# A scan block: stores moved behind loads on SyncE, two copies moved from VectorE to ScalarE, running sums one pair later

## The chip, the cores and the metric

The kernel runs on one NeuronCore of a Trainium2 chip, as one program: TensorE (PE), VectorE (DVE), ScalarE (ACT), GpSimd (POOL) and SyncE (SP), which issues most of the DMAs. Each engine works through its own instructions in order and waits on semaphores. The metric is the device time of one execution in microseconds; the median of several runs counts.

## The reference

Two layers on an image of 2 x 96 x 48 x 48. The part that the change touches is the selective scan of layer 0, over L = 2304 positions, E = 192 channels, N = 16 states, in K = 4 directions:

```python
dbc = jnp.einsum('bkcl,krc->bkrl', xs, x_proj_w)
dlt, b, c = (dbc[:, :, :R], dbc[:, :, R:R + N], dbc[:, :, R + N:])
dlt = softplus(jnp.einsum('bkrl,kdr->bkdl', dlt, dt_proj_w) + dt_proj_b[None, :, :, None])
dA = dlt[..., None] * A_log[None, :, :, None, :]
phi = jnp.exp(-jnp.cumsum(dA, axis=3))
dbx = dlt[..., None] * jnp.swapaxes(b, 2, 3)[:, :, None] * xs[..., None]
h = phi * jnp.cumsum(dbx / (phi + 1e-12), axis=3)
y = jnp.einsum('bkdln,bknl->bkdl', h, c) + Ds[None, :, :, None]
...
```

After it come a gate, three convolutions, a Fourier mixing layer and a quantized feed-forward; the change leaves them alone.

## The kernel before

The function `scan` cuts each direction into 19 chunks of 122 positions. A *step* is one chunk of one of the two images, so there are 4 x 19 x 2 = 152 steps. Four chunks of both images make a *group*: eight steps, the last group of a direction six, 20 groups in all. `first[g]` is the first step of group g; below, f stands for it.

Every engine runs the same loop `for s_ in range(FROM, UNTIL)`. In step `s_`:

- TensorE fills two PSUM banks in turn (`bank_items`, `fill`): mostly z, the exponents of step s_+2, in six pieces (the last two of step s_+3's first pieces at the end), and for each pair p of states the `triangle`, a matmul that sums over time, two pairs ahead of VectorE. A bank is filled again only when the item before the last one in it has been read (`bank_free`).
- ScalarE works on step s_+2: six `decay` (exponential of z into `phi`), three `guard_log`, three `gain`, which give 1/(phi + eps), and between them `scale_states` for pair 4 of step s_ (so VectorE weighs seven pairs of eight). In even steps `copy_y` follows.
- VectorE does, pair by pair, `weigh(s_, p)` (times phi and C) and `drive(s_ + 1, p)` (gain times B times x). The drive of pair 0 waits for all three gains of its step.
- GpSimd multiplies the states of pair 4 by phi, and adds the pairs up (`halve`, `add_halves`, `add_quads`); in even steps it adds y to the sum. TensorE then sums over states (`sum_states`), in the middle of even steps.
- SyncE loads z's operand for step s_+4 (`load_z`, six DMAs into one of three buffers); it comes from DRAM, where the exponents' parts of the group were stored.

A group is prepared ahead of its first step f: at s_ = f-12 TensorE projects x to dt, B and C (`dbc`) and `copy_dbc` takes them out of PSUM; at f-11 TensorE forms dt and ScalarE takes the softplus (with two table loads), GpSimd then multiplies by x (`times_x`); at f-10 VectorE makes three running sums (`running_sum`, `keep_sums`); at f-9 and f-8 GpSimd splits them into three bf16 parts (`split_first`, `split_rest`, 1464 columns each); SyncE stores the parts (`store_parts`); at f-7 TensorE turns B and C and `copy_bc` takes them out of PSUM. At f-4 the first `load_z` of the group reads the stored parts.

Leads are written as constants: `DBC_LEAD, DT_LEAD, CUM_LEAD, PART_LEAD, BC_LEAD = 12, 11, 10, 9, 7`, and `due(s_, lead)` gives the group, if any, whose f is s_ + lead.

Of the kernel before, what the change touches and what calls it, by code (L numbers as in the profile page):

```python
# [23 lines left out]
ACT = mybir.ActivationFunctionType  # L24
# [8 lines left out]
TILES = 3  # L33
# [41 lines left out]
def link(eng, count, ins):  # L75

    count.inc(ins)
    eng.wait_ge(count.sem, count.n)
# [10 lines left out]
ROWS = 122  # L89
NCH = -(-L // ROWS)  # L90
GCH = 4
GPK = -(-NCH // GCH)
# [10 lines left out]
DBC = B * R + 2 * B * N  # L103
# [197 lines left out]
def scan(nc, d, s):  # L301

    with ExitStack() as ctx:
# [91 lines left out]
        @block.sync  # L395
        def _(sp):
            def load_xi(g):
                k, lo = g // GPK, g % GPK * GW
                lo = L - lo - width[g] if k % 2 else lo
                if g == 1:  # L400
                    sp.wait_ge(s.xi_stored, 16 * TILES)
                if k == 2 and g % GPK == 0:
                    sp.wait_ge(s.turned_stored, 16 * TILES)
                if g > 1:
                    sp.wait_ge(dtx_done, g)
                sp.dma_start(xg[:, :, 0:width[g]], s.xi_dram[k // 2, :, :, lo:lo + width[g]]).then_inc(xg_in, 16)

            def store_parts(g):
                for part in range(3):
                    sp.wait_ge(parts_done, 3 * g + part + 1)  # L410
                    sp.dma_start(s.zc_dram[g, part].rearrange("(u p) c -> p u c", p=EM)[:, :, 0:held[g]],
                                 parts[:, part, :, 0:held[g]]).then_inc(zc_out, 16)

            def load_z(j):
                g, b = group_of(j), j % B
                lo = chunk_of(j) % GCH * ROWS
                sp.wait_ge(zc_out, 48 * (g + 1))
                if j >= ZR:
                    sp.wait_ge(z_mm, ZQ * (j - ZR + 1))
                for i, part in enumerate(TERMS):  # L420
                    src = s.zc_dram[g, part, b * E:(b + 1) * E, lo:lo + ROWS].rearrange("(g e) c -> e g c", e=DE)
                    sp.dma_start(zt[i * DE:(i + 1) * DE, j % ZR, :, 0:ROWS], src).then_inc(z_in[j % ZR], 16)

            load_xi(1)
            for s_ in range(FROM, UNTIL):
                if (g := due(s_, PART_LEAD - 1)) is not None:
                    store_parts(g)
                if real(s_ + 4):
                    load_z(s_ + 4)
                if (g := due(s_, DBC_LEAD + 4)) is not None and g > 1:  # L430
                    load_xi(g)
                    k = g // GPK + 1
                    if g % GPK == 2 and 2 <= k < K:
                        sp.wait_ge(dt_mm, TILES * GPK * (k - 1))
                        sp.dma_start(s.wdt[:, k % 2, :, :], d["wdt"][:, k]).then_inc(wdt_in[k % 2], 16)
            sp.wait_ge(dbc_mm, NG)
            sp.dma_start(s.gate_center[:, :, :], d["e_center"]).then_inc(s.gate_in, 16)
            load_rest = [g for g in range(2, NG) if first[g] - DBC_LEAD - 4 < FROM]
            assert not load_rest
# [96 lines left out]
        def _(act):  # L536
# [42 lines left out]
            def scale_states(j):  # L579
# [7 lines left out]
                                               scale=bc[0:ROWS + 1, group_of(j) % 2, chunk_of(j) % GCH, col:col + 1])  # L587
                ins.then_inc(scaled, 1)

            def copy_y(ci):  # L590
                act.wait_ge(y_mm, ci + 1)
                if ci:
                    act.wait_ge(y_added, ci)
                nc.scalar.activation(stage[:, :], ps_y[:, 0:TILES * ROWS], ACT.Copy).then_inc(y_copied, 1)

            for s_ in range(FROM, UNTIL):
                j = s_ + 2
                if real(j):
                    for q in range(4):
                        decay(j, q)  # L600
                    guard_log(j, 0)
                    decay(j, 4)
                    guard_log(j, 1)
                    if real(s_):
                        scale_states(s_)
                    decay(j, 5)
                    gain(j, 0)
                    guard_log(j, 2)
                    gain(j, 1)
                    gain(j, 2)  # L610
                elif real(s_):
                    scale_states(s_)
                if s_ % 2 == 0 and real(s_ - 2):
                    copy_y((s_ - 2) // 2)
                if (g := due(s_, DT_LEAD)) is not None:
                    softplus(g)

# [133 lines left out]
        def _(dve):  # L751
            v_ = nc.vector
# [31 lines left out]
                                                  by_gd(ps_s[0:ROWS + 1, i % 3, h * E:(h + 1) * E]), ALU.mult, ALU.mult)  # L784
                ins.then_inc(w_done, 1)

            def copy_dbc(g):
                dve.wait_ge(dbc_mm, g + 1)
                if g:
                    dve.wait_ge(dt_mm, TILES * g)  # L790
                    dve.wait_ge(bc_mm, g)
                if width[g] < held[g]:
                    link(dve, pads, v_.memset(dbc[:, width[g]:held[g]], 0.0))
                src = ps_z[0:DBC, at["dbc", g, 0] % 2, 0:width[g]]
                v_.tensor_copy(dbc[:, 0:width[g]], src[:, ::-1] if g // GPK % 2 else src).then_inc(dbc_copied, 1)

            def copy_bc(g):
                n = held[g] // ROWS
                dve.wait_ge(bc_mm, g + 1)
                dve.wait_ge(set_up, 2)  # L800
                if g >= 2:
                    dve.wait_ge(w_done, 7 * first[g - 1])
                    dve.wait_ge(scaled, first[g - 1])
                v_.tensor_copy(bc[0:ROWS, g % 2, 0:n, :],
                               ps_z[0:ROWS, at["bc", g, 0] % 2, 0:n * 64].rearrange("p (c m) -> p c m", m=64)
                               ).then_inc(bc_copied, 1)

            def running_sum(g, u):
                if u == 0:
                    dve.wait_ge(dtx_done, g + 1)  # L810
                    if g:
                        dve.wait_ge(cum_done, g)
                a = dt[:, u, 0:width[g]]
                cum_step.inc(v_.tensor_tensor_scan(a, a, a, 0.0 if g % GPK == 0 else cum_last[:, u:u + 1],  # L814
                                                   ALU.add, ALU.max))
# [5 lines left out]
            for s_ in range(FROM, UNTIL):  # L821
                g = due(s_, CUM_LEAD)
                for p in range(8):
                    if real(s_):
                        weigh(s_, p)
                    if real(s_ + 1):
                        drive(s_ + 1, p)
                    if g is not None and p in (3, 4, 5):
                        running_sum(g, p - 3)
                    if g is not None and p == 7:  # L830
                        keep_sums(g)
                if (g := due(s_, DBC_LEAD)) is not None:
                    copy_dbc(g)
                if (g := due(s_, BC_LEAD)) is not None:
                    copy_bc(g)


def gate(nc, d, s):
# [1066 lines left out]
```

## Time and profile before

| | |
|---|---|
| median of 3 runs | 2652.02 us (2650.82 to 2654.26) |
| profiled execution, own time | 2653.27 us |
| its span in the profile | 2651.4 us |
| mean granted TensorE clock | 0.898 of full speed |

The profile is of one execution. Busy time is the time in which an engine has an instruction in work; idle time in brackets is put down to the work that ended it. "Issue" is a wait for nothing that the profile shows, a DMA's semaphore among them. The granted clock of TensorE is 1.00 at 2.4 GHz and 0.50 at 1.2 GHz.

### The profile page before, as it was taken

Reading aid. Unit: us, or ns where it says so; the run is one execution under the profiler, and the core shown is the slowest. Engines: PE = TensorE matmul, PEld = TensorE weight load, DVE = VectorE, ACT = ScalarE, POOL = GpSimd, SP = SyncE. Lnnn points to the kernel's source line nnn. Section 1 sums busy time; section 2 is a strip of 40 time slices with the busy share of each in tenths; the row PEclk is TensorE's granted clock in tenths of the full one; section 3 lists DMA queues with packets and bytes.
Section 4 is the critical chain, followed back from the end, with each engine's and each line's share of the span. In section 5 each row is a group of like instructions: output and inputs, shape, how many; then the busy total and the mean of one; then the engine's idle time right before and its main releaser. Section 6 shows DMA issues by size and latency. Waiting matters only on the chain. (4 is left out here: it accounts for less than half of the span.)

```text
span 2651.4 us, 31989 instructions
## 1 busy us (share of the span) xinstructions
PE 2133.3 (80%) x8970; PEld 1341.9 (51%) x8970; DVE 2022.7 (76%) x5068; ACT 1886.2 (71%) x2685; POOL 1732.9 (65%) x1539
## 2 busy tenths in 40 slices
PE   6578878878887888787888788788787884689995
PEld 3244544545544545444454444454454442479982
DVE  7388788878878978888888887887894499553336
ACT  2398888878888978888898887887893553423336
POOL 3568888778888878879877887887886184000001
PEclk9689899998989989899898998998998987789996
DMA  2321221132022112212211212212111100102111
GB/s 63 132 57 29 44 51 41 25 53 55 20 53 49 31 35 55 52 20 55 47 34 39 53 27 47 51 25 47 38 27 50 27 0 0 35 0 51 24 42 32
DMA packets 229028, 107.06 MB, mean 40 GB/s; under 512 B 193379, under 2 KB 224923, under 8 KB 227416
## 3 DMA queue, kind: packets, MB, share of 16 engines
q1 hardware_dynamic: 228576, 104.36, 18.1%
q8 instruction: 78, 1.28, 0.2%
q14 instruction: 94, 0.77, 0.1%
q0 software_dynamic: 112, 0.53, 0.1%
q10 hardware_dynamic: 168, 0.12, 0.0%
HBM read 74.74 MB, written 30.21 MB: 40 GB/s over the span
## 5 line engine op out<-in xcount | busy, mean ns | idle before, releaser
L487 PE MATMUL n_ps_s<-s_u,s_tri 123*123 123x384 f32 (+1 forms) x2432 | 1067.4, 536 | 123.3 <-ACT s_u L585 68.5
L770 DVE SCALAR_TENSOR_TENSOR s_u<-s_u,n_bc,n_ps_x 122x192 f32<-122x192 f32 x2432 | 877.6, 406 | 46.9 <-issue 25.6
L782 DVE SCALAR_TENSOR_TENSOR s_u<-s_phi,n_bc,n_ps_s 123x192 f32<-123x192 f32 x2128 | 776.7, 405 | 164.5 <-PE n_ps_s L487 164.0
L677 POOL TENSOR_TENSOR n_half<-s_u 122x384 f32<-122x384 f32 x608 | 632.2, 1046 | 143.0 <-DVE s_u L782 126.2
L559 ACT ACTIVATE s_phi<-n_ps_z 123x512 f32<-123x512 f32 x912 | 532.2, 603 | 261.0 <-PE n_ps_z L455 256.4
L487 PEld LDWEIGHTS n_ps_s<-s_u,s_tri 123*123 123x123 f32 (+1 forms) x2432 | 398.3, 200 | 293.1 <-issue 138.0
L455 PE MATMUL n_ps_z<-n_ad,n_z 96*123 96x256 bf16 x1824 | 382.0, 306 | 195.8 <-issue 124.8
L455 PEld LDWEIGHTS n_ps_z<-n_ad,n_z 96*123 96x123 bf16 x1824 | 255.5, 152 | 540.2 <-issue 313.1
L571 ACT ACTIVATE s_u<-s_phi,s_eps 122x1024 f32<-122x1024 f32 x456 | 524.6, 1150 | 0.0
L576 ACT ACTIVATE s_u<-s_u 122x1024 f32<-122x1024 f32 x456 | 470.3, 1073 | 0.0
L681 POOL TENSOR_TENSOR n_half<-n_half 122x384 f32<-122x384 f32 x304 | 304.6, 1002 | 11.9
L668 POOL TENSOR_TENSOR s_u<-s_u,s_phi 122x384 f32<-122x384 f32 x152 | 162.4, 1068 | 130.0 <-ACT s_u L585 109.5
L1696 POOL TENSOR_TENSOR s_x<-s_x,q_y 96x512 f32<-96x512 f32 x9 | 10.5, 1167 | 361.0 <-ACT q_y L1689 361.0
L515 PEld LDWEIGHTS n_ps_y<-s_ident,n_quad 122*128 122x128 f32 x1216 | 149.3, 194 | 28.6 <-POOL n_quad L689 8.7
L689 POOL TENSOR_TENSOR n_quad<-n_half 122x384 f32<-122x384 f32 x152 | 151.9, 999 | 11.9
L515 PE MATMUL n_ps_y<-s_ident,n_quad 122*128 122x122 f32 x1216 | 149.6, 277 | 7.7 <-POOL n_quad L689 7.7
L1540 ACT ACTIVATE p_v<-p_ps 96x384 f32<-96x384 f32 x48 | 41.8, 870 | 126.2 <-PE p_ps L1461 82.5
L585 ACT ACTIVATE s_u<-n_ps_s,n_bc 123x192 f32<-123x192 f32 x304 | 110.9, 422 | 6.1 <-PE n_ps_s L487 6.1
L1555 DVE COPY p_v<-p_ps 96x384 f32<-96x384 f32 x48 | 41.2, 858 | 89.2 <-PE p_ps L1461 45.2
L471 PE MATMUL n_ps_z<-n_dbc,s_wdt 12*128 12x488 f32 (+1 forms) x120 | 71.1, 705 | 24.9 <-ACT n_dt L547 21.3
L814 DVE TENSOR_TENSOR_SCAN n_dt<-n_dt,n_cum_last 128x488 f32<-128x488 f32 (+1 forms) x48 | 68.5, 1429 | 27.8 <-POOL s_low L640 27.8
L640 POOL TENSOR_TENSOR s_low<-n_dt,n_xg 128x1464 f32<-128x1464 f32 (+1 forms) x19 | 58.9, 3099 | 37.9 <-ACT n_dt L547 37.5
(212 smaller groups left out, 2548.2 us busy)
## 6 DMA issues: line engine op xcount, KB each, us to landing
n_z<-zc_scratch SPq DMA_DIRECT2D x912, 45.8 KB, 2.8
zc_scratch<-n_parts SPq DMA_DIRECT2D x48, 366.0 KB, 3.1
n_xg<-xi_scratch SPq DMA_DIRECT2D x15, 732.0 KB, 5.1
s_tw<-in_tw SPq DMA_DIRECT2D x8, 648.0 KB, 4.7
xi_scratch<-s_phi SPq DMA_DIRECT2D x3, 1152.0 KB, 4.2
xi_scratch<-s_u SPq DMA_DIRECT2D x3, 1152.0 KB, 8.2
p_ti<-in_ti SPq DMA_DIRECT2D x8, 432.0 KB, 3.8
zc_scratch<-n_parts SPq DMA_DIRECT2D x12, 274.5 KB, 2.6
```

Of the source, the lines that this page charges most:

```text
L455: mm = nc.tensor.matmul(ps_z[0:ROWS + 1, i % 2, h * N * DE:(h + 1) * N * DE], zt[:, a % ZR, pos, :], ad[:, a // KSTEPS % 2, gd, :], start= ...
L487: nc.tensor.matmul(ps_s[0:ROWS + 1, i % 3, 0:2 * E], s.tri[0:n, :], xs[0:n, j % B, p * 2 * E:(p + 1) * 2 * E], start=True, stop=True).then ...
L515: mm = nc.tensor.matmul(ps_y[:, t * ROWS:(t + 1) * ROWS], src, unit, start=(a == 0), stop=(a == len(srcs) - 1))
L559: nc.scalar.activation(phi[0:ROWS + 1, j % PR, q * BANK:(q + 1) * BANK], ps_z[0:ROWS + 1, at["z", j, q] % 2, :], ACT.Exp, scale=-1.0).then ...
L571: nc.scalar.activation(gs[0:ROWS, j % 2, wide(h)], phi[0:ROWS, j % PR, wide(h)], ACT.Ln, bias=s.eps[0:ROWS, 1:2]).then_inc(log_done, 1)
L576: nc.scalar.activation(gs[0:ROWS, j % 2, wide(h)], gs[0:ROWS, j % 2, wide(h)], ACT.Exp, scale=-1.0).then_inc(g_done, 1)
L668: p_.tensor_tensor(x, x, state, ALU.mult).then_inc(weighed, 1)
L677: p_.tensor_tensor(half[:, i, :], x[:, 0:2 * E], x[:, 2 * E:4 * E], ALU.add).then_inc(halved, 1)
L681: half_step.inc(p_.tensor_tensor(half[:, i, :], half[:, i, :], half[:, i + 1, :], ALU.add))
L689: p_.tensor_tensor(quad[:, j % B, :, lo:lo + E], two(0), two(2), ALU.add).then_inc(quad_done, 1)
L770: ins = v_.scalar_tensor_tensor(by_gd(xs[0:ROWS, j % B, n * E:(n + 1) * E]), by_state(gs[0:ROWS, j % 2, :], n), scalar(j, ROWS, 0, n), by_ ...
L782: ins = v_.scalar_tensor_tensor(by_gd(xs[0:ROWS + 1, j % B, n * E:(n + 1) * E]), by_state(phi[0:ROWS + 1, j % PR, :], n), scalar(j, ROWS + ...
```

## The change

SyncE's stores of the parts of group g are issued one step later (s_ = f-7 instead of f-8) and, in that step, after the z load. `copy_dbc` and `copy_bc` go from VectorE to ScalarE, where they follow `copy_y` and stand ahead of `softplus` in the loop; they become activations of the kind Copy, and the memset of the padding becomes a Copy scaled by zero. The running sums are made after pairs 4, 5 and 6 instead of 3, 4 and 5.

```diff
             for s_ in range(FROM, UNTIL):
-                if (g := due(s_, PART_LEAD - 1)) is not None:
-                    store_parts(g)
                 if real(s_ + 4):
                     load_z(s_ + 4)
+                if (g := due(s_, PART_LEAD - 2)) is not None:
+                    store_parts(g)
                 if (g := due(s_, DBC_LEAD + 4)) is not None and g > 1:
                     load_xi(g)
...
+            def copy_dbc(g):
+                act.wait_ge(dbc_mm, g + 1)
+                if g:
+                    act.wait_ge(dt_mm, TILES * g)
+                    act.wait_ge(bc_mm, g)
+                if width[g] < held[g]:
+                    link(act, pads, nc.scalar.activation(dbc[:, width[g]:held[g]], s.ident[0:DBC, 0:held[g] - width[g]],
+                                                         ACT.Copy, scale=0.0))
+                src = ps_z[0:DBC, at["dbc", g, 0] % 2, 0:width[g]]
+                nc.scalar.activation(dbc[:, 0:width[g]], src[:, ::-1] if g // GPK % 2 else src, ACT.Copy
+                                     ).then_inc(dbc_copied, 1)
+
+            def copy_bc(g):
+                n = held[g] // ROWS
+                act.wait_ge(bc_mm, g + 1)
+                act.wait_ge(set_up, 2)
+                if g >= 2:
+                    act.wait_ge(w_done, 7 * first[g - 1])
+                    act.wait_ge(scaled, first[g - 1])
+                nc.scalar.activation(bc[0:ROWS, g % 2, 0:n, :],
+                                     ps_z[0:ROWS, at["bc", g, 0] % 2, 0:n * 64].rearrange("p (c m) -> p c m", m=64),
+                                     ACT.Copy).then_inc(bc_copied, 1)
...
                     copy_y((s_ - 2) // 2)
+                if (g := due(s_, DBC_LEAD)) is not None:
+                    copy_dbc(g)
+                if (g := due(s_, BC_LEAD)) is not None:
+                    copy_bc(g)
                 if (g := due(s_, DT_LEAD)) is not None:
                     softplus(g)
...
-                    if g is not None and p in (3, 4, 5):
-                        running_sum(g, p - 3)
+                    if g is not None and p in (4, 5, 6):
+                        running_sum(g, p - 4)
                     if g is not None and p == 7:
                         keep_sums(g)
-                if (g := due(s_, DBC_LEAD)) is not None:
-                    copy_dbc(g)
-                if (g := due(s_, BC_LEAD)) is not None:
-                    copy_bc(g)
```

The two functions of the same names on VectorE (with `v_.tensor_copy` and `v_.memset`) are removed.

## Rows read from the trace of the kernel before

**Rows 1.** The page, busy time of each engine, share and instructions.
```profile
PE 2133.3 (80%) x8970; PEld 1341.9 (51%) x8970; DVE 2022.7 (76%) x5068; ACT 1886.2 (71%) x2685; POOL 1732.9 (65%) x1539
```
**Rows 2.** Windows (stretch, us, busy time, PEclk, DMA): ScalarE's steps, f = 46.
```profile
565.45:578.05 12.60, 11.17 (x50) 6.70 (x50) 9.41 (x29) 10.21 (x17) 10.51 (x11) 1.00 0.13 24
578.05:594.92 16.87, 14.62 (x44) 6.93 (x44) 14.26 (x44) 14.39 (x19) 9.59 (x10) 0.87 0.10 17
594.92:606.56 11.64, 10.78 (x47) 7.30 (x46) 10.87 (x24) 10.17 (x15) 9.28 (x7) 0.74 0.14 26
...
626.95:643.01 16.06, 8.69 (x40) 5.39 (x39) 12.07 (x37) 9.85 (x15) 15.67 (x15) 0.86 0.36 93
643.01:655.42 12.41, 12.01 (x51) 8.19 (x50) 8.31 (x25) 10.18 (x15) 7.78 (x9) 0.77 0.68 94
...
1916.41:1987.97 71.56, 61.49 (x287) 38.55 (x288) 69.02 (x211) 69.44 (x103) 60.26 (x66) 1.00 0.13 26
```
**Rows 3.** Timeline of SyncE's queue, 600 to 660 us (start, us, what).
```profile
619.99 16.86 SPq L411 DMA_DIRECT2D zc_scratch<-n_parts  x3
636.95 2.94 SPq L422 DMA_DIRECT2D n_z<-zc_scratch  x6
```
**Rows 4.** Timeline of GpSimd, 617 to 645 us.
```profile
633.49 2.97 POOL L659 TENSOR_TENSOR n_parts<-n_dt,n_parts 128x1464 bf16<-128x1464 f32 x1
...
643.48 0.99 POOL L689 TENSOR_TENSOR n_quad<-n_half 122x384 f32<-122x384 f32 x1
```
**Rows 5.** Timeline of TensorE, two stretches (in brackets: idle before, releaser).
```profile
575.17 2.62 PE L464 MATMUL n_ps_z<-n_xg,s_xp 128*76 128x488 f32 x6
...
578.54 0.43 PE L455 MATMUL n_ps_z<-n_ad,n_z 96*123 96x256 bf16 x2 [0.54 <-DVE n_dbc L795]
...
634.91 0.97 PE L475 MATMUL n_ps_z<-s_ident,n_dbc 76*122 76x64 f32 x8
642.32 1.08 PE L455 MATMUL n_ps_z<-n_ad,n_z 96*123 96x256 bf16 x4 [6.45 <-issue]
```
**Rows 6.** Timeline of ScalarE, three stretches.
```profile
578.05 0.60 ACT L559 ACTIVATE s_phi<-n_ps_z 123x512 f32<-123x512 f32 x1 [2.08 <-PE n_ps_z L455]
...
604.31 2.01 ACT L576 ACTIVATE s_u<-s_u 122x1024 f32<-122x1024 f32 x2
...
635.08 2.02 ACT L576 ACTIVATE s_u<-s_u 122x1024 f32<-122x1024 f32 x2
643.01 1.09 ACT L559 ACTIVATE s_phi<-n_ps_z 123x512 f32<-123x512 f32 x2 [5.91 <-PE n_ps_z L455]
```
**Rows 7.** Waits of TensorE, 200 to 2010 us (total, times, longest).
```profile
PE n_ps_z L455 <- issue: 117.8, 18, 7.6
```
**Rows 8.** Windows, ScalarE's steps f-7 and f-6 together, 19 groups: first, sum.
```profile
155.46:180.00 24.54, 18.89 (x87) 12.70 (x88) 20.34 (x62) 19.89 (x31) 20.48 (x19) 0.93 0.55 108
...
sum 539.99, PE 385.24 PEld 249.91 DVE 385.38 ACT 379.20 POOL 447.44; mean PE 20.28 PEld 13.15 DVE 20.28 ACT 19.96 POOL 23.55
```
**Rows 9.** Groups of instructions (busy us, mean ns of one, idle before and releaser).
```profile
L795 DVE COPY n_dbc<-n_ps_z 76x488 f32<-76x488 f32 x16 | 10.6, 662 | 61.1 <-PE n_ps_z L464 61.0
...
L594 ACT ACTIVATE n_stage<-n_ps_y 128x366 f32<-128x366 f32 x76 | 37.2, 489 | 17.0 <-PE n_ps_y L515 17.0
L547 ACT ACTIVATE n_dt<-n_ps_z,s_evec 128x488 f32<-128x488 f32 (+1 forms) x60 | 36.6, 642 | 28.5 <-PE n_ps_z L471 28.1
```
**Rows 10.** Timeline of VectorE, three stretches.
```profile
577.83 0.66 DVE L795 COPY n_dbc<-n_ps_z 76x488 f32<-76x488 f32 x1 [2.97 <-PE n_ps_z L464]
...
597.01 1.95 DVE L814 TENSOR_TENSOR_SCAN n_dt<-n_dt,n_cum_last 128x488 f32<-128x488 f32 x1 [0.78 <-POOL s_low L640]
...
606.68 0.73 DVE L770 SCALAR_TENSOR_TENSOR s_u<-s_u,n_bc,n_ps_x 122x192 f32<-122x192 f32 x2
...
635.91 0.42 DVE L804 COPY n_bc<-n_ps_z 122x256 f32<-122x256 f32 x1
...
637.57 0.74 DVE L770 SCALAR_TENSOR_TENSOR s_u<-s_u,n_bc,n_ps_x 122x192 f32<-122x192 f32 x2 [0.59 <-POOL n_half L677]
```

More of the change, by code:

```diff
@@ L785, in weigh @@
                 ins.then_inc(w_done, 1)
[L787 to L806, printed above, removed]
             def running_sum(g, u):
```

## The prediction

> **What bounds the kernel now.** I read the page's busy shares first: TensorE 80%, VectorE 76%, ScalarE 71%, GpSimd 65% [rows 1]. No engine is full, so the averages hide where the time goes, and the scan (152 steps, most of the span) has to be read step by step. I cut one group of eight steps at the first exponential of each step on ScalarE, because ScalarE proves to be the engine that sets the pace: near the end of the scan seven steps without group work take 71.56 us, 10.22 each, and ScalarE is busy for 69.44 of them with VectorE at 69.02 and the clock at 1.00 (the last line of [rows 2]). A step without group work is therefore full; only steps with group work can give something.
>
> In the windows of [rows 2], with f the first step of the group being prepared (here 46), the lines are the ScalarE periods of steps f-12, f-11, f-10, f-7 and f-6. They take 12.60, 16.87, 11.64, 16.06 and 12.41 us instead of 10.22. Each has its own reason. In f-11 ScalarE itself is busy for 14.39 (the softplus with its two table loads). In f-12 it is busy for 10.21 of 12.60 and in f-7 for 9.85 of 16.06: there it waits.
>
> The wait in f-7 is the large one. SyncE starts the stores of the split parts at 619.99 and is held by them for 16.86 us, because the second and third part wait for GpSimd; only at 636.95 come the six z loads of step f-4 behind them [rows 3]. GpSimd ends the last part at 636.46 [rows 4]. TensorE, which has formed B and C (ending at 635.88), stands 6.45 us until that load has landed [rows 5], ScalarE 5.91 us [rows 6], and VectorE stops behind it. The waits list calls this wait of TensorE "issue", since a DMA semaphore has no engine as releaser: 18 of them, 117.8 us [rows 7], one for every group but the first two. After the stall TensorE is granted half speed, 1.2 GHz, for a time (0.86 and 0.77 in these two windows [rows 2]); so f-6 is long as well.
>
> **The change part by part.** (a) *Stores behind the loads.* The stores move one step later in SyncE's order (lead 7 instead of 8) and behind the z load of that step. So the loads of f-4 and f-3 go out before the wait for GpSimd, and the load of f-2 is the first behind it. That one goes out when the late load goes now, at 636.95, and could be used from 642.32 on, as the late one is [rows 5]; but TensorE wants it at the end of step f-5, two steps later than the 635.88 at which it wants the late one, so at 635.88 + 20.4 = 656.3. Covered by 14 us. The load of the group's own first step, which waits for the stores to land, comes later still.
> What this is worth: the periods of f-7 and f-6 together were 540.0 us over the 19 groups [rows 8]. Unstalled they are two steps of 10.22 in 16 groups (327.0) and 10.22 + 12.60 in the three where f-6 is also the next group's f-12 (68.5): 395.5. Saving 144.5 us. Bounds: only the waits of TensorE, 117.8, if the clock is lowered there all the same; the whole 144.5 otherwise. I take 144.5, as the windows without a long wait of TensorE, f-12 and the seven steps near the end, have clock 1.00.
>
> (b) *dt, B and C copied by ScalarE (copy_dbc).* VectorE copies it in 662 ns (long form), after a wait [rows 9]. On ScalarE a copy from PSUM of 366 columns takes 489 ns and a softplus, mostly of 488, on the mean 642 [rows 9], so 0.6 us, 20 times: 0 to 12 us. It lies in f-12, where ScalarE has ended its gains and copy_y and idles for 2.08 us until z of the next step, which stands in TensorE's queue behind the very projection (575.17 to 577.79) that the copy waits for [rows 5, 6]. The copy starts at the same 577.83 at which VectorE's starts now [rows 10], takes no longer, and frees the bank for the second z at the same time. I take 0. If that idle time were gone, the 12 us would count.
> On VectorE the wait of 2.97 us and the copy vanish. What is late next: VectorE runs two pairs of the next step (their triangles were issued ahead), then stands for the third triangle, which is queued on TensorE behind the projection and the z that waits for the copied bank (578.54 [rows 5]); and at the end of f-11 its drive waits for ScalarE's gains, which are no earlier. So it gains nothing: 0, with 3.5 us x 19 = 67 as the other end if VectorE were the bound there; the idle VectorE and the full ScalarE speak against that end.
>
> (c) *copy_bc by ScalarE.* 256 columns, 0.42 us on VectorE [rows 10]. On ScalarE it comes between the last gain of f-7 and the first exponential of f-6, where, once (a) holds, nothing idles, and the second z bank is freed only when it is done, as 0.54 us of TensorE's wait in f-12 shows for the other copy [rows 5]. Bounds 0.35 us (the copy alone, an estimate: VectorE's 0.42 less what overlaps with its neighbours) to 0.9 (with that wait); I take 0.6 x 19 = 11.4 us. Queued behind it: the exponentials of the next step on ScalarE, and on TensorE the second z and the third triangle of f-6, for which VectorE has two pairs in hand. The waits moved along with it (w_done, scaled) are met a step before, except after the short groups, where VectorE's last weigh of the step must be done: on VectorE the copy follows that weigh and starts at 635.91, while ScalarE ends its gains at 637.10 [rows 6, 10], so there is 1.2 us to spare.
> The memset of four short groups becomes a ScalarE copy of 14 columns with its own wait: nothing to 0.49 us (copy_y, the shortest copy of ScalarE shown [rows 9]); I take 0.25, 4 x 0.25 = 1 us.
> The Trainium skill (ScalarE: Activation LUTs, Rules for kernel authors) speaks against (b) and (c): plain element-wise work belongs on VectorE. By the per-instruction price of the same page (186 ns + 0.833 ns per column, neighbours overlapping by 93) the two copies would fill 0.50 and 0.31 us of ScalarE, an estimate of 16 us for all groups, and the result would be 2524 us; its price for 366 columns, 491 ns, agrees with the row's 489 [rows 9].
>
> (d) *Running sums one pair later.* The first sum waits 0.78 us for GpSimd's product today [rows 10]; a pair later that wait is filled with work. The length of VectorE's work in f-10 stays the same, so it cannot lose. It could gain 0.78 x 19 = 15 us. But VectorE begins the next drive at 606.68, and ScalarE ends the gain which that drive needs at 606.32 [rows 6, 10]: 0.36 us at most is to be had before ScalarE holds it, and ScalarE is not held by VectorE there. I take 0.
>
> Sum against the profiled execution's own 2653.3 us: -144.5 + 0 + 11.4 + 1 + 0 = -132, so 2521. The median of the runs shown is 1.2 us under that execution: **2520 us**. The ends of the terms: -144.5 + 0.35 x 19 - 15 - 1 gives 2500; -117.8 + 0.9 x 19 + 12 + 2 gives 2567.
>
> **The rivals.**
> *A. Part of the stall comes back as GpSimd's lateness or as half clock.* GpSimd is a whole step behind at 636: VectorE already waits 0.59 us for its halves [rows 10], and the stall lets it catch up; it is not through with its step before 644.47 [rows 4], and TensorE's sum over states, in the second half of f-6, waits for that. For it: GpSimd is busy 15.67 of 16.06 us in the window of f-7 [rows 2]. Against: without group work it is busy for 60.26 / 7 = 8.6 us per step [rows 2] and there are 10.2, so it catches up anyway. Price: 0.6 us x 19 = 11, or, if TensorE's idling lowers the clock in f-6 as now, 12.41 - 10.22 = 2.2 x 19 = 42: 2531 to 2573.
> *B. More is freed.* VectorE's idle time at f-12 and f-10 proves to be on the path, or the clock stays full in f-10 (0.74 now [rows 2]), where ScalarE loses 11.64 - 10.22 = 1.4 us per group: 19 x 1.4 = 27, and 15 from (d): 2480 to 2500. For it: the low clock there costs visibly. Against: TensorE's wait in f-11 for the softplus to free a bank remains, and grows if VectorE is ahead.
> *C. The stall only moves.* The load of f-2 would have to be late by more than its cover of 14 us: GpSimd's splits would have to end a step and a half later than they do. Then little or nothing is gained and (c) is paid: 2650 to 2664.
> *D. Slower: ScalarE's in-order queue holds TensorE.* z, triangles and so VectorE stand behind a bank that ScalarE frees only after its last gain. At f-7 the matrices are formed at 635.88 and the gains end at 637.10: 1.2 us now. It decides from 144.5 / 19 = 7.6 us per group on, 3.8 at each of the two copies, which is more than a third of a step by which ScalarE would have to be behind; at 5 us each, 2653 + 19 x 2.4 = 2699. Against: ScalarE ends its gains of f-12 before the projection is even formed [rows 5, 6].
>
> **How the numbers follow.** My forecast, 2500 to 2535 us, 0.62; A 0.18; B 0.11; C 0.04; D 0.05. C is split between slower by over 0.2% (5 us, about what a measurement of this kernel can tell from no change) and less. Faster 0.91, same 0.02, slower 0.07. The range from 2490 to 2560 takes in the forecast, most of A and half of B.
>
> **What would show it.** In the profile after: the z loads of f-4 and f-3 ahead of the stores in SyncE's order; no "issue" waits of 6 us on TensorE; the two windows of f-7 and f-6 at 10.3 to 10.9 us each with clock 1.00; ScalarE's idle time before exponentials down by about 140 us; f-12, f-11, f-10 as long as now; scans without a wait for GpSimd. The prediction is wrong if TensorE waits for a z load at another step, if f-6 is still at half clock, if VectorE's waits for GpSimd's halves grow to more than a microsecond per group, or if f-12 grows because the copy starts after 577.8.

## The result and the profile after

The changed kernel takes 2537.06 us (median of 4 runs, 2536.88 to 2537.58) against 2653.14 us (4 runs of the kernel before, 2650.82 to 2656.12): a ratio of 0.9562, 95% interval 0.9546 to 0.9579, 116 us less. The prediction said 2520 and, for its likeliest case, 2500 to 2535. The time lies 17 us above the one number and 2 us outside that case's own range. The profiled execution took 2537.58 us, 115.7 less than the one before, with a mean granted clock of 0.917 (0.898).

The page's busy line, which answers to [rows 1]: TensorE and VectorE are busy 46 and 20 us less, ScalarE 16 more, GpSimd as long as before.

```profile
PE 2087.7 (82%) x8970; PEld 1322.2 (52%) x8970; DVE 2002.2 (79%) x5024; ACT 1902.0 (75%) x2729; POOL 1730.9 (68%) x1539
```

The windows of [rows 2] in the changed kernel, ScalarE's steps f-12, f-11, f-10, f-7 and f-6 of the same group, f = 46:

```profile
538.47:551.31 12.84, 11.18 (x50) 6.70 (x50) 11.88 (x36) 10.67 (x17) 12.10 (x13) 1.00 0.14 24
551.31:567.85 16.54, 13.82 (x44) 6.95 (x44) 11.38 (x35) 14.38 (x21) 9.26 (x10) 0.87 0.09 17
567.85:579.49 11.64, 10.80 (x47) 7.32 (x46) 11.20 (x24) 10.17 (x16) 9.30 (x7) 0.74 0.15 26
599.88:610.17 10.29, 8.23 (x38) 4.78 (x36) 9.69 (x30) 9.99 (x17) 10.05 (x9) 1.00 0.12 38
610.17:621.96 11.79, 11.06 (x51) 7.68 (x52) 10.23 (x31) 10.27 (x16) 11.40 (x13) 0.86 0.37 80
```

f-7 went from 16.06 to 10.29 us: the stall is gone, and ScalarE is busy for 9.99 of it. But f-6 went only from 12.41 to 11.79, and its clock is 0.86, not the 1.00 that the prediction named. SyncE's queue shows the new order (answers to [rows 3]): a z load, then the stores, which hold the queue for 13.27 us, and the later loads behind them.

```profile
593.74 2.72 SPq L422 DMA_DIRECT2D n_z<-zc_scratch  x6
596.51 13.27 SPq L411 DMA_DIRECT2D zc_scratch<-n_parts  x3
609.88 30.04 SPq L422 DMA_DIRECT2D n_z<-zc_scratch  x24
```

So the stores still wait for GpSimd; nobody waits for what stands behind them. The stretch around copy_bc on TensorE (answers to the second stretch of [rows 5]) and on ScalarE shows what f-6 now loses:

```profile
607.84 0.97 PE L475 MATMUL n_ps_z<-s_ident,n_dbc 76*122 76x64 f32 x8
608.64 0.39 PE L455 MATMUL n_ps_z<-n_ad,n_z 96*123 96x256 bf16 x2
610.36 0.43 PE L455 MATMUL n_ps_z<-n_ad,n_z 96*123 96x256 bf16 x2 [1.33 <-ACT n_bc L609]
610.62 0.81 PE L487 MATMUL n_ps_s<-s_u,s_tri 123*123 123x384 f32 x2
...
613.26 1.49 PE L487 MATMUL n_ps_s<-s_u,s_tri 123*123 123x384 f32 x2
```
```profile
608.01 2.02 ACT L576 ACTIVATE s_u<-s_u 122x1024 f32<-122x1024 f32 x2
609.90 0.40 ACT L609 ACTIVATE n_bc<-n_ps_z 122x256 f32<-122x256 f32 x1
610.17 1.25 ACT L559 ACTIVATE s_phi<-n_ps_z 123x512 f32<-123x512 f32 x2
...
613.50 0.60 ACT L559 ACTIVATE s_phi<-n_ps_z 123x512 f32<-123x512 f32 x1 [1.11 <-PE n_ps_z L455]
```

The matrices are formed at 608.81; ScalarE's queue holds two gains until 609.9, the copy takes 0.40, and TensorE stands 1.33 us for the bank. A little later the same pair of triangles takes 1.49 us for 0.81: half clock, 1.2 GHz. ScalarE, which works without a gap until 611.4, waits 0.37 and then 1.11 us for z.

The waits of TensorE and VectorE, 200 to 1900 us (total, times, longest). The "issue" row of [rows 7] is gone; the row of copy_bc is new; VectorE waits for GpSimd's halves 22.6 us in 17 waits (13.6 us in 14 before); three of them, 6.1 us, stand behind an operation of GpSimd that is described below.

```profile
PE n_ps_z L455 <- ACT n_bc L609: 24.5, 18, 1.5
...
PE n_ps_y L515 <- POOL n_quad L716: 2.5, 5, 0.8
...
DVE s_u L797 <- POOL n_half L704: 22.6, 17, 2.8
DVE n_dt L820 <- POOL s_low L667: 3.5, 6, 0.9
```

The windows of f-7 and f-6 together (answers to [rows 8]: two of the 19, and the sum), and then the sums over the 18 windows of f-12 and the 18 of f-11:

```profile
246.12:267.36 21.24, 18.04 (x88) 11.32 (x87) 19.75 (x61) 20.31 (x31) 20.61 (x20) 1.00 0.26 63
...
599.88:621.96 22.08, 19.29 (x89) 12.46 (x88) 19.92 (x61) 20.26 (x31) 21.45 (x21) 0.92 0.25 61
...
sum 426.50, PE 363.85 PEld 229.59 DVE 383.04 ACT 385.83 POOL 413.54; mean PE 19.15 PEld 12.08 DVE 20.16 ACT 20.31 POOL 21.77
...
sum 240.66, PE 208.87 PEld 127.15 DVE 214.73 ACT 193.34 POOL 222.46; mean PE 11.60 PEld 7.06 DVE 11.93 ACT 10.74 POOL 12.36
...
sum 285.23, PE 233.59 PEld 119.48 DVE 208.55 ACT 257.47 POOL 181.06; mean PE 12.98 PEld 6.64 DVE 11.59 ACT 14.30 POOL 10.06
```

In the kernel before, these sums were:

```profile
sum 229.62, PE 205.87 PEld 125.25 DVE 163.94 ACT 183.75 POOL 188.29; mean PE 11.44 PEld 6.96 DVE 9.11 ACT 10.21 POOL 10.46
...
sum 296.61, PE 256.63 PEld 122.47 DVE 258.29 ACT 257.70 POOL 185.62; mean PE 14.26 PEld 6.80 DVE 14.35 ACT 14.32 POOL 10.31
```

The balance: f-7 and f-6 give 539.99 - 426.50 = 113.5 us. f-12 loses 12 (three of its 18 windows are also an f-6 and count there), f-11 gives 11.4, and the other steps some 3. That is the 115.7. Of the 19 pairs, 12 have a clock of 0.92 or 0.93 and seven have 1.00.

The 12 us of f-12 are mostly three windows, one in each of the first three directions: 16.28, 14.09 and 15.75 us, the other twelve 12.30 or 12.85. In the first of them, GpSimd, VectorE, TensorE and ScalarE one after the other:

```profile
272.77 5.37 POOL L654 TENSOR_TENSOR n_ad<-s_a_part,s_eye 96x3072 bf16<-96x3072 bf16 x1
278.10 1.98 POOL L704 TENSOR_TENSOR n_half<-s_u 122x384 f32<-122x384 f32 x2
...
279.25 0.74 DVE L797 SCALAR_TENSOR_TENSOR s_u<-s_u,n_bc,n_ps_x 122x192 f32<-122x192 f32 x2 [2.26 <-POOL n_half L704]
...
280.78 1.61 PE L487 MATMUL n_ps_s<-s_u,s_tri 123*123 123x384 f32 x2 [1.46 <-DVE s_u L809]
...
293.17 0.57 ACT L599 ACTIVATE n_dbc<-n_ps_z 76x488 f32<-76x488 f32 x1 [3.27 <-PE n_ps_z L464]
```

Once in each of the first three directions, in step 10 of its 38, GpSimd spreads A over the exponents' matrix for the next direction (`spread`, 5.37 us). Step 10 is an f-6: GpSimd has just ended the splits and is late. Before, the stall in step 9 let it catch up first; with the stall put back (e2 below) the same three windows take 12.84 to 12.86 us. Now VectorE stands 2.26 us for a half, TensorE behind VectorE, the clock falls (two triangles take 1.61 us for 0.81), and the projection to dt, B and C comes late: ScalarE waits 3.27 us for it, 1.87 in the group of f = 46. The prediction did not have this operation at all.

### The profile page after: what moved, and what is told of

It is laid out like the page before. It is cut to its first block and busy times, and to the rows that moved or that the text cites. A ratio compares the mean times of both kernels' runs of the same rounds, so it can differ in the third digit from the quotient of the medians.

```text
span 2535.6 us, 31989 instructions
## 1 busy us (share of the span) xinstructions
PE 2087.7 (82%) x8970; PEld 1322.2 (52%) x8970; DVE 2002.2 (79%) x5024; ACT 1902.0 (75%) x2729; POOL 1730.9 (68%) x1539
## 5 line engine op out<-in xcount | busy, mean ns | idle before, releaser
L487 PE MATMUL n_ps_s<-s_u,s_tri 123*123 123x384 f32 (+1 forms) x2432 | 1043.3, 527 | 128.8 <-ACT s_u L585 93.2
L704 POOL TENSOR_TENSOR n_half<-s_u 122x384 f32<-122x384 f32 x608 | 642.6, 1066 | 68.0 <-DVE s_u L809 51.5
L455 PEld LDWEIGHTS n_ps_z<-n_ad,n_z 96*123 96x123 bf16 x1824 | 245.6, 147 | 439.0 <-issue 177.7
L455 PE MATMUL n_ps_z<-n_ad,n_z 96*123 96x256 bf16 x1824 | 373.1, 297 | 103.8 <-ACT s_phi L559 59.2
L695 POOL TENSOR_TENSOR s_u<-s_u,s_phi 122x384 f32<-122x384 f32 x152 | 153.3, 1008 | 95.3 <-ACT s_u L585 87.7
L471 PE MATMUL n_ps_z<-n_dbc,s_wdt 12*128 12x488 f32 (+1 forms) x120 | 64.3, 645 | 38.3 <-ACT n_dt L547 36.8
```

Of the source, the lines that this page charges most:

```text
L455: mm = nc.tensor.matmul(ps_z[0:ROWS + 1, i % 2, h * N * DE:(h + 1) * N * DE], zt[:, a % ZR, pos, :], ad[:, a // KSTEPS % 2, gd, :], start= ...
L487: nc.tensor.matmul(ps_s[0:ROWS + 1, i % 3, 0:2 * E], s.tri[0:n, :], xs[0:n, j % B, p * 2 * E:(p + 1) * 2 * E], start=True, stop=True).then ...
L695: p_.tensor_tensor(x, x, state, ALU.mult).then_inc(weighed, 1)
L704: p_.tensor_tensor(half[:, i, :], x[:, 0:2 * E], x[:, 2 * E:4 * E], ALU.add).then_inc(halved, 1)
```

## The experiments

All times are medians over 4 to 11 runs of the kernel; ratios are to the kernel before, run on the same chip. That kernel's median is 2649.8 to 2653.1 us from batch to batch, so a difference of a few microseconds between two batches is safer read from the ratios.

**e1_stores.** The kernel before with the store move alone.

```diff
-                if (g := due(s_, PART_LEAD - 1)) is not None:
-                    store_parts(g)
                 if real(s_ + 4):
                     load_z(s_ + 4)
+                if (g := due(s_, PART_LEAD - 2)) is not None:
+                    store_parts(g)
```

> The kernel before with the stores alone moved behind the z loads, one step later; both copies and the running sums as before. If the whole gain is the stall of TensorE behind the stores (18 waits of 6.5 us and the half clock after them), this alone gives 120 to 135 us, some 2518 to 2530 us, more than the whole change, since copy_bc then costs ScalarE nothing. Rival: the copies and the later sums carry a part of the 116 us of the whole change; then this stays at 2545 us or above.

2531.25 us, 0.9549 (0.9536 to 0.9562), 1.25 us above the range that was expected. The stores alone carry the whole gain; the rest of the change costs 5.8 us on top of them by the medians and 3.4 by the ratios, whose intervals overlap. The 19 pairs of f-7 and f-6, all at clock 1.00:

```profile
sum 411.09, PE 354.32 PEld 215.06 DVE 379.38 ACT 379.49 POOL 398.98; mean PE 18.65 PEld 11.32 DVE 19.97 ACT 19.97 POOL 21.00
```

So unstalled, without a copy on ScalarE, the pairs still take 15.6 us more than the forecast's 395.5.

**e2_copies.** The changed kernel with the stores put back where they were.

```diff
+                if (g := due(s_, PART_LEAD - 1)) is not None:
+                    store_parts(g)
                 if real(s_ + 4):
                     load_z(s_ + 4)
-                if (g := due(s_, PART_LEAD - 2)) is not None:
-                    store_parts(g)
```

> The changed kernel with the stores put back ahead of the z loads (lead 8); copies on ScalarE and later sums stay. If they bring nothing by themselves, 2645 to 2660 us, and TensorE's 18 waits without a releaser are back with some 6 us each. Rival: the copies free VectorE on the path; then 2635 us or less.

2645.30 us, 0.9975 (0.9964 to 0.9985). TensorE's waits show the old stall:

```profile
PE n_ps_z L455 <- issue: 115.1, 18, 7.5
```

The copies and the later sums are worth 0.25% while the stall stands: in the profiled execution, the fastest of the eleven (2634.50 us), f-11 falls from 296.61 to 282.21 us over its 18 windows and f-12 rises from 229.62 to 234.66. Without the stall they are by e1 no gain, and rather a small loss.

**e3_bc_back.** The changed kernel with copy_bc on VectorE again, where it was.

```diff
-            def copy_bc(g):
-                act.wait_ge(bc_mm, g + 1)
...
+            def copy_bc(g):
+                dve.wait_ge(bc_mm, g + 1)
...
                         keep_sums(g)
+                if (g := due(s_, BC_LEAD)) is not None:
+                    copy_bc(g)
```

> The changed kernel with copy_bc alone back on VectorE. Theory: in f-6 TensorE waits 1.3 us for a bank that ScalarE frees only after its last gain, and this wait makes the granted clock fall in 12 of 19 groups; with the copy on VectorE both go, f-7 and f-6 take 20.5 us instead of 22.1, and the kernel 2510 to 2525 us. Rival: the clock falls because forming B and C gives TensorE little work, whoever copies; then only ScalarE's 0.3 us per group is won, 2530 to 2535 us, and the half clock stays in f-6. Second rival: VectorE has no time for it, because GpSimd holds it there; then no gain.

2524.11 us, 0.9523 (0.951 to 0.9536), 13 us under the changed kernel (10 by the ratios). The same group's pair, the sum of the 19 (none has a clock under 1.00), and TensorE's two waits that belong to it:

```profile
595.57:616.86 21.29, 18.46 (x88) 11.26 (x87) 20.09 (x62) 19.91 (x30) 20.66 (x20) 1.00 0.27 62
...
sum 411.12, PE 354.50 PEld 215.09 DVE 386.77 ACT 380.13 POOL 398.94; mean PE 18.66 PEld 11.32 DVE 20.36 ACT 20.01 POOL 21.00
...
PE n_ps_y L515 <- POOL n_quad L703: 21.7, 16, 7.7
...
PE n_ps_z L455 <- DVE n_bc L808: 5.9, 18, 0.4
```

VectorE frees the bank 1.0 us earlier than ScalarE (0.33 us of waiting each for 1.36), and the half clock in f-6 is gone in every group. What is left is TensorE's sum over states, which waits for GpSimd: 15 waits of 0.9 us, 14.0 in all, one of them behind the spread (the sixteenth, of 7.7 us, is at the end of the scan, where each of these kernels has one).

**e4_dbc_back.** The changed kernel with copy_dbc on VectorE again.

```diff
-            def copy_dbc(g):
-                act.wait_ge(dbc_mm, g + 1)
...
+            def copy_dbc(g):
+                dve.wait_ge(dbc_mm, g + 1)
...
                         keep_sums(g)
+                if (g := due(s_, DBC_LEAD)) is not None:
+                    copy_dbc(g)
```

> The changed kernel with copy_dbc alone back on VectorE. By the prediction this copy is worth 0 on either engine: 2533 to 2541 us. Rival: f-12 grew by 0.3 us per group and f-11 became 0.7 us shorter because of this copy; then f-12 falls to 12.4 us, f-11 rises to 16.5, and the kernel takes 2543 to 2548 us.

2536.24 us, 0.9566 (0.9553 to 0.9579): no difference. Its sums over f-12 and f-11:

```profile
sum 231.42, PE 205.31 PEld 124.29 DVE 169.35 ACT 184.17 POOL 216.46; mean PE 11.41 PEld 6.91 DVE 9.41 ACT 10.23 POOL 12.03
...
sum 293.68, PE 250.78 PEld 119.98 DVE 259.89 ACT 257.59 POOL 190.75; mean PE 13.93 PEld 6.67 DVE 14.44 ACT 14.31 POOL 10.60
```

With the copy on ScalarE, as in the changed kernel, the f-12 windows take 9.2 us more and the f-11 windows 8.5 us less. Of the 9.2 only some 5 are the copy's: it adds 0.25 or 0.39 us to each window, as e2 shows too (234.66 - 229.62 = 5.0). The rest lies in the three windows behind the spread and the three that are also an f-6, which differ from trace to trace: those behind the spread take 13.83, 13.59 and 15.48 us here, but 15.98, 14.92 and 15.41 in e1, where the copy is on VectorE as well. The zero of the prediction is a difference of two effects, neither of which it named.

**e5_sums_back.** The changed kernel with the running sums after pairs 3, 4 and 5.

```diff
-                    if g is not None and p in (4, 5, 6):
-                        running_sum(g, p - 4)
+                    if g is not None and p in (3, 4, 5):
+                        running_sum(g, p - 3)
```

> The changed kernel with the running sums back after pairs 3, 4 and 5. The prediction gave the later place 0 (at most 0.36 us per group): 2535 to 2541 us, the first sum waits for GpSimd again by some 0.8 us per group, f-10 stays at 11.5 us. Rival: the place is worth the 0.78 us per group that the sum waited; then 2545 to 2552 us.

2534.48 us, 0.956 (0.9542 to 0.9578): no difference. VectorE's wait for the product is back, 14.6 us in 16 waits against 3.5 in 6, and the f-10 steps are as long.

**e6_spread.** The changed kernel with the spread three steps later.

```diff
-                if s_ >= 0 and s_ % KSTEPS == 10 and s_ // KSTEPS + 1 < K:
+                if s_ >= 0 and s_ % KSTEPS == 13 and s_ // KSTEPS + 1 < K:
                     spread(s_ // KSTEPS + 1)
```

> The changed kernel with GpSimd's spread (5.4 us, three times in the scan, at the tenth step of a direction) made three steps later, where GpSimd waits for the softplus. Theory: with the stall gone GpSimd has no idle time at that step, VectorE waits 2.3 us for its halves and the f-12 after it takes 14 to 16 us three times; moved, these three are 12.8 again and 6 to 9 us are won: 2528 to 2531 us. Rival: those three f-12 are long for the projection's sake, whatever GpSimd does; then 2537 us and no change of the three.

2545.76 us, 0.9604 (0.9588 to 0.962): 9 us slower, a miss. The three long f-12 are 12.8 us like the rest, so the spread was their cause. But step 13 is an f-11, and three f-10 (14.1, 15.0, 14.1 us for 11.6) and three f-9 (12.6 to 13.7 for 10.0) are long instead. GpSimd and VectorE there:

```profile
310.04 5.36 POOL L654 TENSOR_TENSOR n_ad<-s_a_part,s_eye 96x3072 bf16<-96x3072 bf16 x1
315.36 2.87 POOL L704 TENSOR_TENSOR n_half<-s_u 122x384 f32<-122x384 f32 x2
318.19 0.99 POOL L695 TENSOR_TENSOR s_u<-s_u,s_phi 122x384 f32<-122x384 f32 x1
...
310.11 7.30 DVE L820 TENSOR_TENSOR_SCAN n_dt<-n_dt,n_cum_last 128x488 f32<-128x488 f32 x1 [0.67 <-POOL s_low L667]
...
318.62 1.60 DVE L820 TENSOR_TENSOR_SCAN n_dt<-n_dt,n_cum_last 128x488 f32<-128x488 f32 x1
```

The first running sum, which is released by the product just ahead of the spread, takes 7.30 us.

**e7_order.** The changed kernel with the stores behind the z load, but in the step of before.

```diff
                     load_z(s_ + 4)
-                if (g := due(s_, PART_LEAD - 2)) is not None:
+                if (g := due(s_, PART_LEAD - 1)) is not None:
                     store_parts(g)
```

> The changed kernel with the stores behind the z load of their step but at the old lead (8 instead of 7), so that the load of f-3, not that of f-2, is the first behind the wait for GpSimd. If two steps of cover are needed (the prediction gave 14 us for f-2, so 4 us for f-3), this is still enough: 2535 to 2540 us, no issue wait of TensorE. Rival: the load of f-3 lands too late by some us in every group, and part of the stall of f-6 comes back one step later, in f-5: 2550 to 2600 us.

2537.90 us, 0.9577 (0.9564 to 0.959), and no "issue" wait: the order within the step is enough. The load of f-4 is the one that must not stand behind the stores; that of f-3 has cover.

**e8_split_late.** e3, and GpSimd's second split and the stores each one step later.

```diff
-                if (g := due(s_, PART_LEAD - 2)) is not None:
+                if (g := due(s_, PART_LEAD - 3)) is not None:
                     store_parts(g)
...
-                if (g := due(s_, PART_LEAD - 1)) is not None:
+                if (g := due(s_, PART_LEAD - 2)) is not None:
                     split_rest(g)
```

> The kernel with copy_bc back on VectorE, and the second half of GpSimd's split made one step later (f-7), the stores one step later still (f-6). Theory: what is left over 10.4 us in f-6 (11.4) is GpSimd a step late, for which TensorE's sum over states waits (21.7 us in 16 waits); with a step between the two halves of the split GpSimd has caught up by then, f-6 falls to 10.4 to 10.6 and the kernel from 2524 to 2505 to 2512 us. Rival: f-6 is long because the copy itself delays z there; then f-6 stays at 11.4 and nothing is won. If the stores were now too late for the first z load of their group, an issue wait of TensorE of several us would come at f-3 and the kernel be slower.

2512.33 us, 0.9485 (0.9467 to 0.9502). The pairs, and TensorE's wait for the quads:

```profile
sum 394.81, PE 353.25 PEld 219.88 DVE 385.89 ACT 377.63 POOL 383.37; mean PE 18.59 PEld 11.57 DVE 20.31 ACT 19.88 POOL 20.18
...
PE n_ps_y L515 <- POOL n_quad L703: 7.1, 2, 7.0
```

The time is 0.33 us above the expected range. The wait of 7.0 us is the one at the end of the scan; in f-6 TensorE hardly waits for the quads any more. With GpSimd's lateness and the copy on ScalarE both gone, the pairs are at the forecast's unstalled value, 395.5. The three f-12 behind the spread, though, are now 16.05, 16.08 and 18.05 us.

**e9_all.** e8 with e6's edit.

> The same as the kernel with the late split, and the spread moved three steps later: both terms add if GpSimd's lateness is the cause of both, 2498 to 2505 us, with no f-12 above 12.9 and no f-6 above 10.6. If they are one and the same backlog, the spread adds nothing to the late split.

2521.43 us, 0.9511 (0.9493 to 0.9529): a miss, 9 us slower than e8 for the same reason as e6 (f-10 of 14.1 to 15.1 us, f-9 of 12.5 to 13.5).

**e10_halves.** e8, and the spread cut into two halves, in steps 3 and 11 of a direction.

```diff
-            def spread(k):
+            def spread(k, h):
...
+                part = slice(h * GD * N // 2, (h + 1) * GD * N // 2)
...
-                if s_ >= 0 and s_ % KSTEPS == 10 and s_ // KSTEPS + 1 < K:
-                    spread(s_ // KSTEPS + 1)
+                if s_ >= 0 and s_ % KSTEPS in (3, 11) and s_ // KSTEPS + 1 < K:
+                    spread(s_ // KSTEPS + 1, s_ % KSTEPS // 8)
```

> The kernel with copy_bc on VectorE and the late split, and GpSimd's spread made in two halves (2.7 us each) in two steps f-5 of a direction instead of 5.4 us in one f-6. Theory: GpSimd gains 1.4 to 1.7 us on the others per step and may be a step late before anyone waits; a half fits, the whole does not: the three long f-12 (16.0, 16.1 and 18.0 us) fall to 12.8 and the kernel from 2512 to 2500 to 2506 us. Rival: any added work of GpSimd there is paid in full; then the same 2512 us or above, with the long steps elsewhere.

2506.75 us, 0.9457 (0.9445 to 0.947), 0.75 us above what was expected. It is the fastest, 1.1% under the changed kernel by the ratios. The sum of the f-12 windows, and the halves (busy us, mean ns of one):

```profile
sum 229.03, PE 199.67 PEld 120.63 DVE 213.79 ACT 192.60 POOL 221.73; mean PE 11.09 PEld 6.70 DVE 11.88 ACT 10.70 POOL 12.32
...
L642 POOL TENSOR_TENSOR n_ad<-s_a_part,s_eye 96x1536 bf16<-96x1536 bf16 x8 | 22.1, 2771 | 0.9 <-POOLq L110 0.9
```

f-12 has lost 11.65 us against e8, and the other steps have hardly grown (f-11 by 1.1 us in all, f-7 and f-6 by 0.2). The median fell by 5.6 us only: in the profiled execution the scan begins 3 us later than in e8's, and what follows the scan takes 4 us longer.

**e11_late_act.** e8's later split and stores, with copy_bc left on ScalarE: it separates the two parts that the pairs lose.

```diff
-                if (g := due(s_, PART_LEAD - 2)) is not None:
+                if (g := due(s_, PART_LEAD - 3)) is not None:
                     store_parts(g)
...
-                if (g := due(s_, PART_LEAD - 1)) is not None:
+                if (g := due(s_, PART_LEAD - 2)) is not None:
                     split_rest(g)
```

> The changed kernel, copy_bc on ScalarE, with the late split of the previous experiment (second half at f-7, stores at f-6). It tells apart the two things that make f-6 long in the changed kernel. If TensorE's wait for the bank of copy_bc alone lowers the clock, half clock stays in some ten groups of f-6, and f-6 is 11.2 to 11.8 us: 2525 to 2535 us. Rival: it takes GpSimd's lateness as well; then no half clock, f-6 at 10.8 us and 2518 to 2524 us.

2535.75 us, 0.956 (0.9546 to 0.9575), 0.75 us above what was expected. Two of its pairs, the sum, and TensorE's wait:

```profile
250.25:272.33 22.08, 19.29 (x89) 12.46 (x88) 19.93 (x61) 20.29 (x31) 21.53 (x21) 0.92 0.29 75
344.55:365.60 21.05, 17.84 (x89) 11.59 (x88) 19.77 (x61) 20.17 (x32) 20.50 (x20) 1.00 0.25 69
...
sum 418.89, PE 357.64 PEld 228.31 DVE 383.42 ACT 385.14 POOL 406.33; mean PE 18.82 PEld 12.02 DVE 20.18 ACT 20.27 POOL 21.39
...
PE n_ps_z L455 <- ACT n_bc L609: 24.5, 18, 1.5
```

TensorE waits for copy_bc exactly as in the changed kernel, and 9 of 19 pairs still have a lowered clock. That is no fewer than with GpSimd late: with copy_bc on ScalarE and the second split at f-8 it is 12 in the changed kernel and 9, 10, 8 and 7 in e4 to e7, one trace each. In the five traces with copy_bc on VectorE and no stall (e1, e3, e8, e9, e10) it is none. So GpSimd's lateness is not needed for the half clock; the place of copy_bc is.

## Why the prediction was right or wrong

**(a), the mechanism: right.** SyncE's order was the cause: "issue" waits of 117.8 us are gone, f-7 fell from 16.06 to 10.29, and e1 and e7 show that the move behind the load carries the gain. The cover of the load that now stands behind the stores held: no wait of TensorE for z takes the place of the old one, which disposes of rival C.

The prediction's lower bound for the saving leaves one stall out: the list of [rows 7] begins at 200 us, and the second group's stall, 2.97 us, ends before, at 167.71. All of them make 120.8 us, not 117.8.

**(a) and (c), the size: wrong.** The step that failed is "I take 144.5, as the windows without a long wait of TensorE [...] have clock 1.00", with "so it catches up anyway", by which rival A was set aside. In the prediction's sum f-7 and f-6 give -144.5 + 11.4 = -133.1; the runs show -113.5. Four kernels with the two suspects set each way settle it (f-7 and f-6, sum of 19):

| | second split at f-8 | at f-7 |
|---|---|---|
| copy_bc on ScalarE | 426.50 (changed kernel; clock lowered in 12 pairs); 421.4 to 423.6 (e4 to e7; in 7 to 10) | 418.89 (e11; in 9) |
| copy_bc on VectorE | 411.12 (e3; in none) | 394.81 (e8; in none) |

Without either, the unstalled value is 394.81, where the forecast had 395.5. GpSimd's lateness alone costs 16.3 us. copy_bc on ScalarE alone costs 24.1: in the pairs with full clock 21.05 - 20.39 = 0.66 us each (20.39 is e8's pair), 12.5 in all, where the prediction had 0.6 and 11.4; the other 11.5 are the nine pairs with half clock, 1.0 us and more on top. Both together cost 31.7 in the changed kernel and 26.6 to 28.7 in e4 to e7, less than the sum. That fits TensorE's waits for the quads: 2.5 us in five waits in the changed kernel, where e3 has 14.0 in 15, and all five in pairs at full clock; held by the copy, and more so at half clock, TensorE comes to the quads later.

So 11.4 was about right as the cost of the copy in ScalarE's time, and two terms were missing: the half clock that follows TensorE's wait for the copy's bank, and GpSimd's lateness. The prediction had both effects in rival A at 0.18, priced at 11 us for GpSimd's lateness and 42 with half clock in f-6, though it gave the half clock to TensorE's idling as now and not to copy_bc. Measured are 16 for the lateness and 12 for the half clock, each alone. The time, 2537, lies in A's range of 2531 to 2573, not in the forecast's. The reasoning against A, that GpSimd is busy 8.6 us of a 10.2 us step and "catches up anyway", makes up some 1.6 us per step, while the sum over states, which A itself named, needs the quads in f-6. Two of the prediction's own signs of error came true: f-6 "still at half clock", in 12 of 19 groups, and VectorE's waits for halves at 1.2 us per group.

**Rival D** had the right place: ScalarE's queue holds TensorE at copy_bc, 1.2 us by the rows of before, 1.09 by those of after (608.81 to 609.90). It was judged by the length of the wait, against which 1.2 us is little; the half clock that follows the wait nearly doubled its price.

**(b): 0 was met, by luck.** f-12 did not stay as long as it was and f-11 did not either: the copy adds some 5 us to the one and takes 8.5 from the other (e4), and the two happen to cancel in the time. The prediction's line "f-12, f-11, f-10 as long as now" failed for two of the three. The f-12 steps without a spread grew by 0.25 to 0.4 us (12.84 for 12.60 in this group), the part of the copy's time that found no idle time. ScalarE in that group:

```profile
548.48 0.49 ACT L617 ACTIVATE n_stage<-n_ps_y 128x366 f32<-128x366 f32 x1
550.84 0.57 ACT L599 ACTIVATE n_dbc<-n_ps_z 76x488 f32<-76x488 f32 x1 [1.87 <-PE n_ps_z L464]
551.31 1.22 ACT L559 ACTIVATE s_phi<-n_ps_z 123x512 f32<-123x512 f32 x2
```

The copy starts as early as forecast, 0.04 us after the projection, so the sign "because the copy starts after 577.8" is not it. But nearly all of the 2.08 us of idle time lies ahead of the projection's end: in the kernel before, the first exponential follows that end after 0.26 us (577.79 to 578.05), and now, behind the copy, after 0.51 (550.80 to 551.31).

f-11 takes 282.2 to 291.1 us in the ten traces with copy_dbc on ScalarE and 293.7 to 296.6 in the three with it on VectorE. Why f-11 shortens is not separated further; VectorE, which no longer waits for the projection in f-12 (its busy time there is 11.93 us for 9.11), comes to f-11 with less left to do (11.59 for 14.35).

The Trainium skill (ScalarE: Activation LUTs, Rules for kernel authors) gives plain element-wise work, such as add and mul, to VectorE, by its speed per element; the prediction extended that to these copies. For copy_bc the runs agree in the outcome, 13 us (e3), though the speed of the copy is not the cause; for copy_dbc they show no difference (e4).

**(d): 0 was right**, by e5. **The spread** was in no step and costs about 8 of the 12 us of f-12. It is a second case of rival A's thought: the stall had been GpSimd's slack, as e2 shows.

**B** did not come in f-10, which is 11.64 as before, its clock 0.74 as before. What f-11 gave, 11.4 us, may be VectorE's idle time in f-12 put to use, which was the other half of B; that is not shown.

## What to carry to other kernels

In a queue that is worked off in order, a store that waits for its data belongs behind the loads that are ready, and moving it there can be worth as much as the wait it caused (here 120 us of 2651, one edit). Before pricing the removal of a stall, list the engines that were busy throughout it: they were catching up, and what they owe comes due in the next step. A copy that frees a PSUM bank is to be priced also by how long its queue makes TensorE wait, not by its own duration alone.

## What the runs showed of the hardware

A wait of TensorE of 1.33 us at one place was followed by some microseconds at 1.2 GHz in 12 of 19 groups, in e11 in 9 of 19, with the same waits (24.5 us, 18 times) in both, and in 7 to 10 of 19 in e4 to e7. A wait of 0.33 us there was followed by it in none (e3). Which groups are hit was not settled.

VectorE's running sum beside a GpSimd multiplication ends only after that one: in e6 it starts 0.07 us after the spread and ends 2.01 us after the spread's end at 315.40 (310.11 + 7.30 = 317.41). The second sum starts at 318.62 within an addition's 318.19 to 319.18 and ends 1.04 us after it. With no GpSimd instruction beside it a sum of the same size takes 1.17 us (e6, at 930.40), so most of the 7.30 is waiting, counted as busy; GpSimd's two halves behind the spread take 2.87 us for 1.98. The drives and weighs, which read one operand from PSUM, take 0.73 us for two beside the spread of the changed kernel (272.77 to 278.14) as elsewhere. The Trainium skill (SBUF — State Buffer, Who interferes with whom) says that a VectorE instruction with both inputs in SBUF contends with a GpSimd instruction that reads SBUF, for a port pair that one of them holds at a time, and that the order of issue decides which one blocks; the trace agrees with it.

On ScalarE the copy of 488 columns took 573 ns, on VectorE 662 [rows 9]: the engine's speed was not the reason for either result.
